# Token blocks loaded as four column quarters and transposed by VectorE in 32x32 squares

## What was changed

A block is no longer loaded as 128 rows onto 128 partitions. Partitions 32q to 32q+31 get column quarter q (64 floats) of all 128 rows, four rows per partition. VectorE transposes this in 32x32 squares into the place of the transposed rows, two blocks ahead; the host lays the gate and up weights out in the feature order that results. TensorE's transposes and ScalarE's copy out of PSUM are gone. The gate weight and the id (two floats per row) come by a transfer of their own from the same rows, in place of take_meta. SyncE and ScalarE read their table entries four at a time. Cut to its core:

```diff
+    NXT = 4
+    AHEAD = 2
+    QUAD = 32
...
-        xs = sb("block_rows_s", [P, NXS, ROW])
-        xT = sb("block_rows_t", [P, 2, D])
+        block_rows = sb("block_rows_s", [P, (NXS + NXT) * D])
+        xs = block_rows[:, 0:NXS * D].rearrange("p (s d) -> p s d", d=D)
+        xT = block_rows[:, NXS * D:].rearrange("p (s d) -> p s d", d=D)
...
+            first_rows = [sp.alloc_register(f"first_row{q}") for q in range(4)]
+            columns = [sp.alloc_register(f"pair_column{q}") for q in range(4)]
+
+            def load_block(j, u, taken=None, scattered=None):
+
+                if u % 4 == 0:
+                    sp.reg_load(first_rows, tabs[0:1, bass.ds(j, 4)])
+                    sp.reg_load(columns, tabs[0:1, bass.ds(j + 2 * P, 4)])
                 if taken is not None:
-                    sp.wait_ge(s_xtp, taken)
-                    sp.wait_ge(s_meta, taken)
-                row = sp.value_load(tabs[0:1, bass.ds(j, 1)], min_val=0, max_val=E * CAP - P)
-                sp.dma_start(xs[:, slot, :], bucket_ap[bass.ds(row, P), :]).then_inc(s_xs[slot], 16)
+                    sp.wait_ge(s_xt, taken)
+                if scattered is not None:
+                    sp.wait_ge(s_ys[u % NMETA], scattered)
+                row = sp.snap(first_rows[u % 4], min_val=0, max_val=E * CAP - P)
+                col = sp.snap(columns[u % 4], min_val=D, max_val=D + 2 * (E - 1))
+                slot = u % NXS
+                sp.dma_start(xs[:, slot, :].rearrange("p (g c) -> p g c", g=P // QUAD),
+                             bucket_ap[bass.ds(row, P), 0:D].rearrange("t (q c) -> q t c", q=P // QUAD)).then_inc(s_xs[slot], 16)
+                sp.dma_start(meta[:, u % NMETA, :],
+                             bucket_ap[bass.ds(row, P), bass.ds(col, 2)].rearrange("(p g) c -> g p c", g=P // QUAD)).then_inc(s_xs[slot], 16)
...
             for j in range(EARLY_BLOCKS):
-                load_block(j, j % NXS, j - NXS + 1 if j >= NXS else None)
+                load_block(j, j, j - NXS + 1 if j >= NXS else None, 16 * (j // NMETA) if j >= NMETA else None)
             rows_scattered(EARLY_CHUNK + 1, NCH)
-            with sp.Fori(EARLY_BLOCKS, UNROLL_AT, NXS) as i:
-                for u in range(NXS):
-
-                    load_block(i + u, u % NXS, i + (u - NXS + 1))
+            for j in range(EARLY_BLOCKS, 2 * LP):
+                load_block(j, j, j - NXS + 1, 16 * (j // NMETA))
+            with sp.Fori(2 * LP, UNROLL_AT, LP) as i:
+                for u in range(LP):
+
+                    load_block(i + u, u, i + (u - NXS + 1), i)
             for j in range(UNROLL_AT, BLOCKS):
-                load_block(j, j % NXS, j - NXS + 1)
+                load_block(j, j, j - NXS + 1, 16 * (j // NMETA))
...
-            expert = act.alloc_register("expert_of_block")
-
-            def weights(j, r):
-
-                act.reg_load(expert, tabs[0:1, bass.ds(j + P, 1)])
-                first = act.snap(expert, min_val=0, max_val=(E - 1) * EW)
-                A(ws[:, r, :], W[:, bass.ds(first, KD * 2 * P)], ACT.Copy)
-
-            def rows_t(j, r):
-
-                act.wait_ge(s_xtp, j + 1)
-                A(xT[:, r, :], PS[:, r, 0:D], ACT.Copy).then_inc(s_xt, 1)
+            experts_of = [act.alloc_register(f"expert_of_block{q}") for q in range(4)]
+
+            def weights(j, u):
+
+                if u % 4 == 0:
+                    act.reg_load(experts_of, tabs[0:1, bass.ds(j + P, 4)])
+                first = act.snap(experts_of[u % 4], min_val=0, max_val=(E - 1) * EW)
+                A(ws[:, u % 2, :], W[:, bass.ds(first, KD * 2 * P)], ACT.Copy).then_inc(s_wt, 1)
...
-            def take_meta(j, row, slot, loads, scattered):
-
-                if scattered is not None:
-                    dve.wait_ge(s_ys[slot], scattered)
-                dve.wait_ge(s_xs[row], loads)
-                col = dve.value_load(tabs[0:1, bass.ds(j + 2 * P, 1)], min_val=D, max_val=D + 2 * (E - 1))
-                V.tensor_copy(meta[:, slot, :], xs[:, row, bass.ds(col, 2)]).then_inc(s_meta, 1)
+            def rows_t(j, u, loads):
+
+                slot = u % NXS
+                dve.wait_ge(s_xs[slot], loads)
+                V.transpose(xT[:, u % NXT, :].rearrange("p (k g t) -> p g k t", k=KD, g=P // QUAD),
+                            xs[:, slot, :].rearrange("p (g k c) -> p g k c", k=KD, g=P // QUAD)).then_inc(s_xt, 1)
 
             def hidden(j, r):
 
@@ -1080,7 +1091,6 @@
 
             def block_out(j, r, slot):
 
-                dve.wait_ge(s_meta, j + 1)
                 dve.wait_ge(s_yp, j + 1)
                 TSC(OUTS[slot], PS[:, 6 + r, 0:D], meta[:, slot, 0:1], None, M).then_inc(s_y, 1)
 
@@ -1090,13 +1100,9 @@
                     hidden(s - 1, (u - 1) % 2)
                 if not fixed or 2 <= s:
                     block_out(s - 2, u % 2, (u - 2) % NY)
-                if not fixed or 1 <= s <= BLOCKS:
-                    j = s - 1
-                    if fixed:
-                        loads, scattered = 16 * (j // NXS + 1), 16 * (j // NY) if j >= NY else None
-                    else:
-                        loads, scattered = (s - u) * (16 // NXS) + 16 * ((u - 1) // NXS + 1), (s - u) * (16 // NY) + 16 * ((u - 1) // NY)
-                    take_meta(j, (u - 1) % NXS, (u - 1) % NY, loads, scattered)
+                if not fixed or s + AHEAD < BLOCKS:
+                    loads = 32 * ((s + AHEAD) // NXS + 1) if fixed else (s - u) * (32 // NXS) + 32 * ((u + AHEAD) // NXS + 1)
+                    rows_t(s + AHEAD, u + AHEAD, loads)
 
             adds = {"done": 0}
 
@@ -1112,12 +1118,14 @@
                     c.add(ins)
                 adds["done"] += 1
 
-            for s in range(LP + 1):
+            for j in range(AHEAD):
+                rows_t(j, j, 32)
+            for s in range(LP):
                 step(s, s)
-            with dve.Fori(LP + 1, UNROLL_AT + 1, LP) as i:
+            with dve.Fori(LP, UNROLL_AT, LP) as i:
                 for u in range(LP):
-                    step(i + u, u + 1)
-            for s in range(UNROLL_AT + 1, BLOCKS + 2):
+                    step(i + u, u)
...
-            def rows_t(j, r, slot, loads):
-
-                pe.wait_ge(s_xs[slot], loads)
-                for k in range(KD):
-                    ins = nc.tensor.transpose(PS[:, r, k * P:(k + 1) * P], xs[:, slot, k * P:(k + 1) * P], ident[:])
-                ins.then_inc(s_xtp, 1)
-
-            def gate_up(j, r):
-
+            def gate_up(j, r, t):
+
+                pe.wait_ge(s_wt, j + 1)
                 pe.wait_ge(s_xt, j + 1)
                 for g in range(2):
                     for k in range(KD):
-                        ins = mm(PS[:, 2 + r, g * P:(g + 1) * P], ws[:, r, (2 * k + g) * P:(2 * k + g + 1) * P], xT[:, r, k * P:(k + 1) * P],
+                        ins = mm(PS[:, 2 + r, g * P:(g + 1) * P], ws[:, r, (2 * k + g) * P:(2 * k + g + 1) * P], xT[:, t, k * P:(k + 1) * P],
                                  start=(k == 0), stop=(k == KD - 1))
                 ins.then_inc(s_gup, 1)
 
@@ -1357,11 +1359,8 @@
             def step(s, u):
 
                 fixed = isinstance(s, int)
-                if not fixed or s < BLOCKS:
-                    loads = 16 * (s // NXS + 1) if fixed else (s - u) * (16 // NXS) + 16 * (u // NXS + 1)
-                    rows_t(s, u % 2, u % NXS, loads)
                 if not fixed or 1 <= s <= BLOCKS:
-                    gate_up(s - 1, (u - 1) % 2)
+                    gate_up(s - 1, (u - 1) % 2, (u - 1) % NXT)
...
-    w13 = w13.reshape(2, E, F, K, P).transpose(4, 1, 3, 0, 2).reshape(P, E, K * 2 * F)
+    Q = P // 32
+    w13 = w13.reshape(2, E, F, Q, K, P // Q).transpose(3, 5, 1, 4, 0, 2).reshape(P, E, K * 2 * F)
```

More of the change, by code:

```diff
@@ L178, in preln_recurrence_moe @@
                         (2, 0): (0, 1), (2, 1): (4, 5), (3, 0): (0, 1), (3, 1): (4, 5)}
-        after_loop = xs[:, :, :].rearrange("p s r -> p (s r)")
+        after_loop = block_rows[:]
         PROD = [after_loop[:, n * SEQ:(n + 1) * SEQ] for n in range(4)]
@@ L251, in preln_recurrence_moe @@
         s_pick = sem("scores_used")
-        s_meta = sem("block_meta_taken")
         s_scat = [sem(f"rows_scattered{i}") for i in range(NCH)]
@@ L264, in preln_recurrence_moe @@
         s_xs = [sem(f"block_rows{i}") for i in range(NXS)]
-        s_xtp = sem("block_transposed_psum")
         s_xt = sem("block_transposed")
+        s_wt = sem("block_weights")
         s_gup = sem("block_gate_up_psum")
@@ L377, in _ @@
             rows_scattered(0, EARLY_CHUNK + 1)
-            def load_block(j, slot, taken):
-                if taken is not None:
-                    sp.wait_ge(s_xtp, taken)
-                    sp.wait_ge(s_meta, taken)
-                row = sp.value_load(tabs[0:1, bass.ds(j, 1)], min_val=0, max_val=E * CAP - P)
-                sp.dma_start(xs[:, slot, :], bucket_ap[bass.ds(row, P), :]).then_inc(s_xs[slot], 16)
+            first_rows = [sp.alloc_register(f"first_row{q}") for q in range(4)]
```

(17 more changed lines are left out.)

## What the kernel has to compute

```python
xf = x.reshape(-1, DIM)                      # 2048 tokens x 256
w, idx = _gate(xf, gate_w)                   # 6 experts per token
c = zeros((T, E)).at[arange(T)[:, None], idx].add(w)
g = einsum('td,eid->tei', xf, w11)           # 128 hidden per expert
u = einsum('td,eid->tei', xf, w33)
act = silu(g) * u
y = einsum('tei,te,edi->td', act, c, w22)
shared = silu(xf @ sw1.T) * (xf @ sw3.T) @ sw2.T
return x + y + shared
```

## Baseline

| quantity | before |
|---|---|
| time, median of 3 runs | 441.62 us (441.37 to 446.08) |
| profiled execution: its time / its span | 440.8 us / 439.0 us |
| PE busy | 369.4 us (84%) |
| DVE busy | 296.5 us (68%) |
| ACT busy | 261.9 us (60%) |
| POOL busy | 229.8 us (52%) |
| the chain that ended last | PE 60%, DVE 15%, DMA 9%, ACT 7%, issue 5% |
| DMA | 41851 packets, 87.71 MB, mean 200 GB/s |

### Its profile

The page is one execution under the profiler, slowest core; times in us unless marked ns, Lnnn a source line. Parts: engine busy times, 40 slices in busy tenths (PEclk is TensorE's granted clock), DMA queues, the critical chain, the costliest instruction groups (busy, mean ns, idle before and its releaser), DMA issues.

```text
span 439.0 us, 9449 instructions
## 1 busy us (share of the span) xinstructions
PE 369.4 (84%) x2120; PEld 296.5 (68%) x2121; DVE 296.5 (68%) x1017; ACT 261.9 (60%) x585; POOL 229.8 (52%) x242
## 2 busy tenths in 40 slices
PE   2877786963999588998899999999899979996944
PEld 1643354653664454556799999999799969996933
DVE  3768598999988936862455555555467757775883
ACT  3679787767586225111677777776657657773710
POOL 2000000660778777777777766666556637662650
PEclk9996968795596868999999999999989999998987
DMA  7990000130333999636666766666779788868815
GB/s 239 404 362 5 0 0 1 61 119 0 121 119 126 391 429 382 243 130 210 200 211 209 218 178 203 184 195 194 244 223 337 212 272 263 299 180 299 288 57 186
DMA packets 41851, 87.71 MB, mean 200 GB/s; under 512 B 7204, under 2 KB 32295, under 8 KB 41296
## 3 DMA queue, kind: packets, MB, share of 16 engines
q1 hardware_dynamic: 28384, 54.77, 38.5%
q0 software_dynamic: 10704, 30.07, 18.5%
q10 hardware_dynamic: 2720, 2.40, 1.8%
HBM read 49.81 MB, written 39.71 MB: 204 GB/s over the span
## 4 chain that ended last, share of the span: by engine, by line
PE 60%; DVE 15%; DMA 9%; ACT 7%; issue 5%; DVEq 1%; POOL 1%; SPq 1%; ACTq 0%; POOLq 0%
PE PS L1348 21%; PE PS L1355 11%; PE PS L1236 6%; PE PS L1340 5%; DMA payload_and_xn_t<-choice_rows 5%; PE PS L1214 5%; PE PS L1287 3%; PE PS L1168 3%; DMA resid<-in_x 2%; DVE st L713 2%; PE PS L1191 2%; ACT payload_and_xn_t L586 1%; ACT L636 1%; PE PS L1381 1%; DVEq L1073 1%
## 5 line engine op out<-in xcount | busy, mean ns | idle before, releaser
L454 POOL DMA_INDIRECT bucket_rows<-payload_and_xn_t,dest x96 | 100.7, 1049 | 116.5 <-DVE dest L916 88.8
L1348 PE MATMUL PS<-block_rows_t,block_gate_up_weights 128*128 128x128 f32 x1016 | 136.5, 278 | 0.0
L1348 PEld LDWEIGHTS PS<-block_rows_t,block_gate_up_weights 128*128 128x128 f32 x1016 | 125.1, 194 | 0.9 <-ACT block_rows_t L661 0.7
L656 ACT ACTIVATE block_gate_up_weights<-expert_weights 128x512 f32 x127 | 80.2, 631 | 34.4 <-issue 28.7
L1355 PE MATMUL PS<-expert_weights,block_hidden_t 128*128 x254 | 77.9, 389 | 9.3 <-DVE block_hidden_t L1079 9.3
L470 POOL DMA_INDIRECT choice_rows<-block_out_s,block_meta x64 | 63.7, 995 | 41.0 <-issue 25.2
L661 ACT ACTIVATE block_rows_t<-PS 128x256 f32<-128x256 f32 x127 | 46.4, 365 | 17.4 <-PE PS L1340 17.4
L1074 DVE COPY block_meta<-block_rows_s 128x2 f32 x127 | 23.4, 184 | 48.5 <-issue 48.3
L1079 DVE TENSOR_TENSOR block_hidden_t<-block_silu_t,PS 128x128 f32<-128x128 f32 x127 | 36.2, 285 | 21.5 <-ACT block_silu_t L648 19.0
L1340 PE MATMUL PS<-ident,block_rows_s 128*128 128x128 f32 x254 | 49.1, 275 | 1.4 <-DVE resid L957 1.3
L1108 DVE TENSOR_TENSOR resid<-resid,payload_and_xn_t 128x256 f32<-128x256 f32 x90 | 38.0, 423 | 15.5 <-DMA payload_and_xn_t<-choice_rows 14.3
(11 more groups left out here) (212 smaller groups left out, 504.0 us busy)
## 6 DMA issues: line engine op xcount, KB each, us to landing
block_rows_s<-bucket_rows SPq DMA_DIRECT2D x127, 160.0 KB
payload_and_xn_t<-choice_rows SPq DMA_DIRECT2D x16, 768.0 KB, 5.9
bucket_rows<-pad_rows SPq DMA_DIRECT2D x1, 5120.0 KB, 26.5
expert_weights<-in_experts SPq DMA_DIRECT2D x1, 4224.0 KB, 13.8
expert_weights<-in_experts SPq DMA_DIRECT2D x1, 3456.0 KB, 17.7
expert_weights<-in_experts SPq DMA_DIRECT2D x1, 2688.0 KB, 18.1
resid<-in_x SPq DMA_DIRECT2D x4, 512.0 KB, 9.7
expert_weights<-in_experts SPq DMA_DIRECT2D x1, 1920.0 KB, 15.3
```

Source lines behind the costliest of these rows:

```text
L454: nc.gpsimd.indirect_dma_start(out=bucket_ap[:, :], out_offset=bass.IndirectOffsetOnAxis(ap=dest[:, t, k:k + 1], axis=0), in_=PAY[:, t, :] ...
L656: A(ws[:, r, :], W[:, bass.ds(first, KD * 2 * P)], ACT.Copy)
L1348: ins = mm(PS[:, 2 + r, g * P:(g + 1) * P], ws[:, r, (2 * k + g) * P:(2 * k + g + 1) * P], xT[:, r, k * P:(k + 1) * P], start=(k == 0), st ...
```

## A guess before measuring

The prediction took block loads on four DMA engines as the bound: 16.4/4 + 0.36 = 4.5 us per block, 199.5 + 127 x 4.5 + 28 = 799 us, lowered to 760, 80% range 440 to 860.

## On the chip

Slower: a run takes 37.7% more time than it did.

The changed kernel takes 608.4 us (median of 10 runs, 606.85 to 611.5) against 441.87 us (10 runs): 1.3765 times as long, 95% interval 1.372 to 1.381. That is 166.5 us more.

What follows compares the result with a forecast made beforehand.

Steps and rivals of the forecast that it cites:

- Only four engines carry the load: Block loads: a transfer is cut along both sides' outermost dimension, so four engines carry it, 4.5 us per block with scatter.
- The price of a short packet: Block loads: about 28 ns per 256-byte piece and 16 ns per 8-byte one, 16.4 engine-us per block.
- The prediction's own sum: Whole kernel: loads start at 199.5 us, then 127 blocks of 4.5 us and 28 us of tail, 799 us.
- its step from there to 760: Block loads: with four engines alone at work a piece may be cheaper, so 760 us was taken instead of 799.
- If all 16 engines shared the pieces, 422 us: Block loads: 1.38 us per block instead of 1.55, saving some 20 us; chance of faster by over 1%: 0.16.
- The change frees TensorE: Expert stage: two transposes, 0.38 us, leave TensorE, so by TensorE alone a block takes about 1.2 us instead of 1.55.
- held by its idle time: VectorE: one 128x256 operation replaces a 128x2 copy, and its idle time can hold it.

## Afterwards

### Why the prediction had the right side and cause, and too high a time

The main cause of the outcome: the block loads are carried by four of the 16 DMA engines, because the source's outermost dimension is the four quarters. The change took 608.4 us against 441.9; the prediction said 760, with a range from 440 to 860 so wide that the time's falling into it says little. With the same 512 pieces of 256 bytes and 128 of 8 bytes, but 128 rows outermost in both transfers, the kernel took 462.1 us: 146 of the 166.5 us. With the row load alone walked that way it took 483.0 us, so 125 us are the row load's four engines; the last 21 came with the small transfer, whose issue on SyncE also became shorter (0.57 to 0.48 us). Each transfer ended with 4 completion packets of 4 bytes in the change, and with 16 when 128 rows were outermost, while a 256-byte packet took 18 ns (median) in both.

1. **Only four engines carry the load: right.** The prediction assumed that a transfer is cut along the outermost dimension of both sides. It was an assumption, since no row of the kernel before showed a load with a short outermost dimension on one side. The Trainium skill, page "DMA: Bandwidth & Descriptors", section "Why a DMA increments its semaphore by 16 and not by 1", states that on SyncE's queue the number of engines is the largest up to 16 that divides the outermost sizes of both sides; the runs agree, with 4 completions per transfer for 4 and 128, and 16 for 128 and 128.

2. **The price of a short packet: too high, and this is the step that made 760 of 608.** The prediction took 28 ns for 256 bytes and 16 ns for 8, from a mean of 68 ns per packet before, of which 52 ns were put down to bytes and 16 ns to a fixed cost. The measured packets take 18 and 9 ns. The 68 ns were no price of an engine at rest: in the block loads before, the median of the 1280-byte packets was 55 ns and their mean 72, pulled up by slow ones that I put down to a busy DMA system, and the sum then charged this to every short packet. The four medians (9 ns for 8 bytes, 18 for 256, 46 for 1024, 55 for 1280) lie within half a ns of 8.7 ns plus 0.0362 ns per byte. So both halves of the price were off: about 9 ns fixed instead of 16, and about 28 bytes per ns instead of 22 (estimates from these medians). With the measured prices the same sum stands: 512 x 18 + 128 x 9 ns are 10.4 engine-us per block, on four engines 2.6 us, with 0.36 us for the scatter 2.95 us. From the first load at 199.5 us, with 127 blocks and 28 us of tail, that makes 602 us. The prediction's own sum gave 799 us; its step from there to 760, that a piece may be cheaper when four engines work alone, went the right way, but no number stood behind its size.

3. **If all 16 engines shared the pieces, 422 us: this strongest rival was underpriced.** It left SyncE out. With all engines carrying the same pieces the kernel took 462.1 us, more than before the change, because issuing the two transfers takes 0.55 and 0.48 us and the table reads and gaps bring a block to 1.74 us where they follow each other closely. One more small issue per block added 56 us. Whole rows of 1024 bytes in place of the four pieces, over 128 rows, cut both issues to 0.33 us and gave 425.0 us.

4. **The change frees TensorE: right, but by less than said.** The prediction said about 1.2 us per block by TensorE instead of 1.55. With the loads as plain rows over 128 partitions, and all else as changed, TensorE's shortest turn was 1.32 us and the kernel took 425.0 us, 4.1% less than before (interval 3.3 to 5.0%). What the prediction did not see: GpSimd's scatters follow each other every 1.29 us there without a wait, so no block could take 1.2 us. Row issues were 1.45 us apart on average from 260 to 300 us in that kernel, so SyncE may hold even it; that was not tried. VectorE's transpose of 128x256 floats took 0.44 us and was held by its idle time, as assumed. That kernel transposes rows in a layout that does not serve the computation, so it shows what the new order can give once the loads are plain, and is no finished kernel.

5. **What the chain says and what it means.** After the change the chain puts 31% of the span on SyncE's issue of the small transfer, 1.41 us for 1 KB. With the row load spread and the small transfer as it was, that issue fell to 0.57 us and the time to 483.0 us; with the small transfer spread and the row load left, it stayed at 1.32 us and the kernel took 594.3 us. So its length came from the row load ahead of it. That SyncE is held because the queues of four engines are full is the reading that fits these; the trace shows the hold, not the queue. The sign is one-sided: with whole rows of 1024 bytes, still on four engines, the small transfer's issue took only 0.55 us, and yet the four engines were as full (3.65 of them busy) and the kernel took 507.8 us.

### What to carry to other kernels

Look at the outermost dimension of both sides of a DMA before anything else: 4 against 128 left 12 engines out and cost 125 to 146 us here, while the loads' queue, at 23% of 16 engines, looked idle. Multiply a queue's share by 16 and compare it with the engines that can carry it, counted by the completion packets per transfer. When a chain leads through a DMA issue that is long for its size, change the transfer ahead of it first; a short issue, though, does not clear the engines. Count the issues as well: at 1.3 us per block of compute, two issues of half a microsecond and their table reads were the next limit.

### What the runs showed of the hardware

- Packets from DRAM took 9 ns for 8 bytes, 18 ns for 256, 46 ns for 1024 and 55 ns for 1280 (medians). They fit 8.7 ns plus 0.0362 ns per byte within half a ns. The smallest are not free, but much cheaper than a mean over busy packets suggested.
- SyncE's issue did not follow the number of pieces where nothing held it. It took 0.33 us for 128 whole rows of 1024 bytes over 128 rows, but 0.55 us for 128 whole rows walked four outermost, and also 0.55 us for 512 pieces of 256 bytes over 128 rows. Every walk of three nested dimensions that was not held took 0.55 to 0.58 us (median), on four engines or on 16. The 128 pieces of 8 bytes over 128 rows took 0.48 us to issue behind 512 row pieces and 0.33 us behind plain rows.
- A hold behind the transfer ahead shows up as issue time of the next DMA: 1.41 us for a transfer that takes 0.57 us when the one ahead of it is spread. It was seen with 128 row pieces on each of four engines, and hardly with 32.
